# A four-layer conditional residual kernel: the top-2 layer's x blocks and down weights moved by DMAs that SyncE issues with addresses from registers

## The diff under test

SyncE gathers the blocks and the down weights by DMA: four DMAs (128 x 32) for a half tile, eight for a full one, and one (128 x 512) for the down weights, which now come from DRAM (`sk_dn`). The copies on GpSimd (`gather_x`, `gather_half`) and on ScalarE go. Each slot has a semaphore of its own, and the readers wait on it for 16 counts for each DMA.

```diff
+            def move_half(h):
+                cols = load_regs(sp, cols_of[0:1, QF + h * BT:QF + (h + 1) * BT], (NB - 1) * S)
+                if h >= GR:
+                    sp.wait_ge(gu_done, U_H + 2 * (h - GR) + 2)
+                for m in range(BT):
+                    sp.dma_start(half_x[h % GR][:, bass.ts(m, S)], xT[:, bass.ds(cols[m], S)]).then_inc(half_moved[h % GR], 16)
+            def move_x(t, j):
+                for half in range(2):
+                    cols = load_regs(sp, cols_of[0:1, bass.ds(t * BK + half * BT, BT)], (NB - 1) * S)
+                    for m in range(BT):
+                        sp.dma_start(slot_x[j][:, bass.ts(half * BT + m, S)],
+                                     xT[:, bass.ds(cols[m], S)]).then_inc(x_moved[j], 16)
+            def move_dn(t, j):
+                expert, = tile_experts(sp, t, 1)
+                sp.dma_start(slot_dn[j][:], sk_dn[:, bass.ds(expert * C0, C0), :]).then_inc(dn_moved[j], 16)
+            for t in range(SH_T):
+                sp.wait_ge(x_loaded[t], 16)
+            sp.wait_ge(pads_cleared, 2)
+            sp.wait_ge(tables_ready, 1)
+            for h in range(GR):
+                move_half(h)
             rows = PARTS * E
             sp.wait_ge(masked_split, 1)
             sp.dma_start(masked_dram[0:rows]...)
             sp.dma_start(masked_dram[rows], ident_bf[:])...
+            for j in range(2):
+                move_x(j, j)
+            for h in range(GR, NH):
+                move_half(h)
+            sp.wait_ge(dn_done, U_K - 2)
+            move_dn(0, 0)
+            sp.wait_ge(tile_x_split, 1)
+            move_x(2, 0)
+            sp.wait_ge(dn_done, U_K)
+            move_dn(1, 1)
+            for t in range(2, NF):
+                if t < NF - 1:
+                    sp.wait_ge(tile_x_split, t)
+                    move_x(t + 1, (t + 1) % 2)
+                sp.wait_ge(dn_done, C0 * t + (U_K - C0))
+                move_dn(t, t % 2)
...
-            def next_tile(t, j, first=False, gather=True):
-                if not first:
-                    expert, = tile_experts(pool, t, 1)
-                if gather:
-                    cols = load_regs(pool, cols_of[0:1, bass.ds(t * BK + BK, BX)], (NB - 1) * S)
+            def next_tile(t, j):
+                expert, = tile_experts(pool, t, 1)
                 split_tile_x(t, j)
-                if not first:
-                    split_up(t, j, expert)
-                if gather:
-                    gather_x(1 - j, cols, range(BX)).then_inc(x_filled, 1)
+                split_up(t, j, expert)
...
             def round_tile_x(t, j):
-                act.wait_ge(x_filled, t + 1)
+                act.wait_ge(x_moved[j], (t - j) * (8 * BK) + 16 * BK)
                 nc.scalar.activation(slot_x_hi[j], slot_x[j][:], ACT.Copy).then_inc(tile_x_rounded, 1)
...
-                    if c == 2 and gather:
-                        place = t * BK + (2 * BK + BX)
-                        cols = load_regs(act, cols_of[0:1, bass.ds(place, BK - BX)], (NB - 1) * S)
-                        act.wait_ge(tile_x_split, t + 1)
-                        for m in range(BX, BK):
-                            ins = nc.scalar.activation(slot_x[j][:, bass.ts(m, S)], xT[:, bass.ds(cols[m - BX], S)], ACT.Copy)
-                        ins.then_inc(x_filled_act, 1)
-                    if c == 1:
-                        act.wait_ge(dn_done, U_K - 2 if first else C0 * t + (U_K - C0))
-                        nc.scalar.activation(slot_dn[j][:].rearrange("p (c d) -> p c d", d=D),
-                                             skill_dn[:, bass.ds(experts[0] * C0, C0), :],
-                                             ACT.Copy).then_inc(dn_filled, 1)
...
             def unit_half(h, c):
                 if c == 0:
-                    pe.wait_ge(half_filled, h + 1)
+                    pe.wait_ge(half_moved[h % GR], 16 * BT * (h // GR + 1))
...
             def down_skill(t, j, c):
                 if c == 0:
                     pe.wait_ge(tile_out, t + (T_K - 1))
-                    pe.wait_ge(dn_filled, t + 1)
+                    pe.wait_ge(dn_moved[j], (t - j) * 8 + 16)
```

More of the change, by code:

```diff
@@ L278, in cond_resid_kernel @@
         tile_x_split = sem("tile_x_split")
-        dn_filled = sem("dn_filled")
-        x_filled_act = sem("x_filled_act")
+        dn_moved = [sem(f"dn_moved{j}") for j in range(2)]
+        x_moved = [sem(f"x_moved{j}") for j in range(2)]
         x_filled = sem("x_filled")
-        half_filled = sem("half_filled")
+        half_moved = [sem(f"half_moved{k}") for k in range(GR)]
         half_gu_filled = sem("half_gu_filled")
@@ L362, in _ @@
             sp.dma_start(l1_w[:], l1_dram).then_inc(l1_loaded, 16)
+            QF = NF * BK
+            def move_half(h):
[19 more added lines that the diff above has]
+                move_half(h)
             rows = PARTS * E
@@ L429, in _ @@
                     split_hidden(2 * i + j, j)
[L432 to L435, removed]
             def split_up(t, j, expert):
@@ L445, in split_tile_x @@
                                         ALU.subtract).then_inc(tile_x_split, 1)
-            def next_tile(t, j, first=False, gather=True):
-                if not first:
-                    expert, = tile_experts(pool, t, 1)
-                if gather:
-                    cols = load_regs(pool, cols_of[0:1, bass.ds(t * BK + BK, BX)], (NB - 1) * S)
-                split_tile_x(t, j)
-                if not first:
-                    split_up(t, j, expert)
-                if gather:
-                    gather_x(1 - j, cols, range(BX)).then_inc(x_filled, 1)
[L459 to L469, removed]
+            def next_tile(t, j):
+                expert, = tile_experts(pool, t, 1)
+                split_tile_x(t, j)
+                split_up(t, j, expert)
             for c in range(C0):
                 split_hidden((SH_T - 1) * C0 + c, c % 2)
[L472 to L478, removed]
+            pool.wait_ge(tables_ready, 1)
             split_tile_x(0, 0)
-            gather_x(1, tile_cols(pool, 1)).then_inc(x_filled, 1)
-            next_tile(1, 1, first=True)
-            with pool.Fori(1, NF // 2 - 1) as i:
+            split_tile_x(1, 1)
+            with pool.Fori(1, NF // 2) as i:
                 for j in range(2):
                     next_tile(2 * i + j, j)
-            next_tile(NF - 2, 0)
-            next_tile(NF - 1, 1, gather=False)
             def gather_l1(t, cols):
@@ L598, in half_tiles, with tile_skill @@
                         round_tile_x(0, 0)
-            def tile_skill(t, j, first=False, fill=True, gather=True):
-                experts = tile_experts(act, t, 2 if fill else 1)
+            def tile_skill(t, j, fill=True):
                 if fill:
+                    expert, = tile_experts(act, t + 1, 1)
                     act.wait_ge(gu_done, C0 * t + U_K)
-                    if not first:
-                        act.wait_ge(x_filled_act, t)
                     round_tile_x(t + 1, 1 - j)
-                    fill_hi(1 - j, experts[1])
+                    fill_hi(1 - j, expert)
                 for c in range(C0):
                     gelu(C0 * t + (U_K + c), c)
-                    if c == 2 and gather:
-                        place = t * BK + (2 * BK + BX)
-                        cols = load_regs(act, cols_of[0:1, bass.ds(place, BK - BX)], (NB - 1) * S)
-                        act.wait_ge(tile_x_split, t + 1)
-                        for m in range(BX, BK):
-                            ins = nc.scalar.activation(slot_x[j][:, bass.ts(m, S)], xT[:, bass.ds(cols[m - BX], S)], ACT.Copy)
-                        ins.then_inc(x_filled_act, 1)
-                    if c == 1:
-                        act.wait_ge(dn_done, U_K - 2 if first else C0 * t + (U_K - C0))
-                        nc.scalar.activation(slot_dn[j][:].rearrange("p (c d) -> p c d", d=D),
-                                             skill_dn[:, bass.ds(experts[0] * C0, C0), :],
-                                             ACT.Copy).then_inc(dn_filled, 1)
             half_tiles()
-            tile_skill(0, 0, first=True)
+            tile_skill(0, 0)
             tile_skill(1, 1)
@@ L630, in _ @@
                     tile_skill(2 * i + j, j)
-            tile_skill(NF - 2, 0, gather=False)
-            tile_skill(NF - 1, 1, fill=False, gather=False)
+            tile_skill(NF - 2, 0)
+            tile_skill(NF - 1, 1, fill=False)
             def fill_l1(q, expert):
@@ L1387, in four_l1 @@
                 for j in range(4):
-                    pe.wait_ge(x_filled, t + (NF + j))
+                    pe.wait_ge(x_filled, t + j)
                     pe.wait_ge(l1_filled, t + (j - 1))
@@ L1399, in _ @@
                 else:
-                    pe.wait_ge(x_filled, t + NF)
+                    pe.wait_ge(x_filled, t)
                 pe.wait_ge(l1_filled, t + 1)
```

## What the kernel has to compute

```python
rw = softmax(router_logits)                  # (B, E): 128 sequences, 8 experts
w, sel = top_k(rw, 2)
w = w / w.sum(-1)
dense_w = zeros((B, E)).at[arange(B)[:, None], sel].add(w)

def mlp(x, gate_w, up_w, down_w):            # 128 -> 512 -> 128
    return einsum('bsi,ih->bsh', gelu(x @ gate_w) * (x @ up_w), down_w)

out = sum over e of dense_w[:, e] * mlp(x, skill_gate[e], skill_up[e], skill_down[e])
x = x + out + mlp(x, shared_gate, shared_up, shared_down)
```

## Where the time went without the edit

| | |
|---|---|
| time, median of 3 runs | 354.06 us (352.34 to 354.83) |
| the profiled execution | 353.04 us, span 351.3 us |
| TensorE matmul (PE) busy | 338.4 us, 96% |
| VectorE (DVE) busy | 286.0 us, 81% |
| ScalarE (ACT) busy | 226.0 us, 64% |
| GpSimd (POOL) busy | 201.2 us, 57% |
| DMA queue of SyncE and ScalarE (q1) | 6798 packets, 18.05 MB, 14.7% of 16 engines' span |

### Its profile

How to read it: one execution, slowest core, us unless ns; L and a number is a source line. 1 busy time by engine, 2 the same in 40 slices (tenths; PEclk the granted TensorE clock), 3 DMA queues, 4 the chain that set the end, 5 groups by cost and what they waited for, 6 DMA issues and landing times.

```text
span 351.3 us, 10334 instructions
## 1 busy us (share of the span) xinstructions
PE 338.4 (96%) x2494; PEld 303.8 (86%) x2494; DVE 286.0 (81%) x827; ACT 226.0 (64%) x531; POOL 201.2 (57%) x566
## 2 busy tenths in 40 slices
PE   7899999979999999999999999999989999999996
PEld 6688777757989999999999999999979999997774
DVE  5978996999677988888888888889757988985554
ACT  4333332335557777777777777776578888857773
POOL 5566664759344777777777777775265552006530
PEclk9999999999999999999999999999999999999999
DMA  7999000004000000000000000001730000000113
GB/s 239 448 421 390 0 0 3 1 0 96 0 3 0 5 0 0 0 0 0 0 0 0 0 0 0 0 0 45 153 76 1 0 0 0 0 0 6 62 60 119
DMA packets 7106, 18.68 MB, mean 53 GB/s; under 512 B 3813, under 2 KB 4197, under 8 KB 6629
## 3 DMA queue, kind: packets, MB, share of 16 engines
q1 hardware_dynamic: 6798, 18.05, 14.7%
q10 hardware_dynamic: 288, 0.39, 0.3%
HBM read 15.52 MB, written 2.92 MB: 52 GB/s over the span
## 4 chain that ended last, share of the span: by engine, by line
PE 70%; POOL 3%; DVE 2%; issue 2%; POOLq 1%; ACT 0%; DVEq 0%
PE ps L1332 16%; PE ps L1279 9%; PE ps L1322 9%; PE ps L1323 9%; PE ps L1324 9%; PE ps L1286 4%; PE ps L1302 3%; PE ps L1428 2%; PE ps L1372 2%; PE ps L1313 1%; POOL late L491 1%; PE ps L1447 1%; PE ps L1437 1%; POOL hid_lo L415 1%; POOLq L316 1%
## 5 line engine op out<-in xcount | busy, mean ns | idle before, releaser
L1332 PE MATMUL ps<-hid_buf,slot_down 128*128 128x256 f32 x256 | 75.8, 379 | 0.0
L967 DVE TENSOR_TENSOR hid_buf<-ps,act_buf 128x256 f32<-128x256 f32 x142 | 56.4, 415 | 22.9 <-ACT act_buf L586 21.1
L415 POOL TENSOR_TENSOR hid_lo<-hid_buf,hid_hi 128x512 fp32r<-128x512 f32 x32 | 45.4, 1419 | 28.9 <-DVE hid_hi L884 28.9
L586 ACT ACTIVATE act_buf<-ps 128x256 f32<-128x256 f32 x142 | 50.5, 377 | 16.9 <-PE ps L1324 7.7
L538 ACT ACTIVATE act_buf<-ps 128x512 f32<-128x512 f32 x32 | 19.1, 598 | 48.4 <-PE ps L1205 48.4
L1322 PE MATMUL ps<-x_hi,slot_hi 128*128 128x256 f32 x128 | 47.5, 371 | 0.8 <-DVE slot_lo L961 0.8
L1322 PE MATMUL ps<-x_hi,shared_hi 128*128 128x256 f32 x128 | 47.7, 373 | 0.0
L989 DVE SCALAR_TENSOR_TENSOR x<-ps,w_skill,x 128x32 f32 x256 | 45.6, 239 | 0.4 <-PE ps L1332 0.4
L434 POOL COPY slot_x<-arena 128x32 f32 x196 | 45.1, 277 | 0.2 <-issue 0.2
L444 POOL TENSOR_TENSOR x_lo<-slot_x,x_hi 128x256 fp32r<-128x256 f32 x32 | 23.8, 745 | 37.3 <-ACT x_hi L566 37.3
L1279 PE MATMUL ps<-late,slots 128*128 (+1 forms) x304 | 41.9, 282 | 1.8 <-POOL late L491 1.6
(11 more groups left out here) (221 smaller groups left out, 873.7 us busy)
## 6 DMA issues: line engine op xcount, KB each, us to landing
skill_gu<-in_skill_gate_up_dram SPq DMA_DIRECT2D x1, 4096.0 KB, 15.9
l_w<-in_l_dram SPq DMA_DIRECT2D x1, 3092.0 KB, 27.6
skill_gu<-masked_weight SPq DMA_DIRECT2D x3, 768.0 KB
arena<-in_x_dram SPq DMA_DIRECT2D x8, 256.0 KB, 5.7
arena<-in_skill_down_dram SPq DMA_DIRECT2D x1, 2048.0 KB, 20.7
out_dram<-l_w SPq DMA_DIRECT2D x7, 256.0 KB, 2.0
masked_weight<-arena SPq DMA_DIRECT2D x1, 768.0 KB, 5.0
arena<-in_l_dram SPq DMA_DIRECT2D x1, 576.0 KB, 6.7
```

Of the source, the lines that this page charges most:

```text
L415: nc.gpsimd.tensor_tensor(hid_lo[:, j, :], wide_hid[:, j, :], hid_hi[:, j, :].bitcast(F32), ALU.subtract).then_inc(hid_split, 1)
L586: nc.scalar.activation(act_buf[:, q, :], ps[:, G_BANK + q, 0:UNIT], ACT.Gelu_apprx_tanh).then_inc(act_done, 1)
L967: V.tensor_tensor(hid_buf[:, q, :], ps[:, G_BANK + q, UNIT:2 * UNIT], act_buf[:, q, :], ALU.mult).then_inc(hid_ready, 1)
L1332: T.matmul(ps[:, Y_BANK + 1 - j, 0:KC], slot_dn[j][:, bass.ts(c, D)], hid_buf[:, c, :], start=c == 0, stop=c == C0 - 1).then_inc(dn_done, 1)
```

## Timing with the edit

Change in run time: +20.7%.

| | before | after |
|---|---|---|
| time, median | 354.35 us (352.34 to 354.83) | 427.59 us (425.97 to 427.94) |
| the profiled execution | 353.04 us, span 351.3 us | 427.24 us, span 425.6 us |
| TensorE matmul busy | 96% | 86% |
| ScalarE busy | 226.0 us | 195.0 us |
| GpSimd busy | 201.2 us | 154.7 us |

The kernel became slower by a ratio of 1.2067 (95% interval 1.2018 to 1.2117), 73 us. ScalarE and GpSimd shed 31 and 46 us of work, as the diff says, and the time went the other way.

A forecast was written before the change was run, and what follows sets the result against it. TensorE was taken to bound the top-2 stage at 4.57 us per tile, until SyncE at 5.1 became slowest. About 30 tiles times 0.5 us gave 16 us, plus one or two at the entry: 371 us, range 353 to 402.

The forecast's parts named there:

- That TensorE bounds the stage: Top-2 stage: TensorE, busy 8.00 of 8.00 us, sets 4.57 us per tile; 1.4 us GpSimd and 0.98 us ScalarE savings win nothing.
- That SyncE becomes the slowest and its lead is soon gone: Full tiles: SyncE needs 4.7 to 5.9 us per tile against 4.57, its lead used up after a tile or two.
- The price of an issue: SyncE per full tile: 0.42 to 0.56 us per DMA issue, so nine issues take 3.8 to 5.0 us.
- the middle of 4.7 and 5.9: SyncE's time per full tile, issues plus 0.9 us of register loads, with the middle put at 5.1 us.
- The entry: Stage start: 16 x issues, 7 to 9 us, stand ahead of the fifth half tile's blocks, costing one or two us.
- The strongest way to the other side: Full tiles: 0.4 us issues hide register loads, SyncE stays under 4.57 us, time 353.5 us; within 1% given 0.22.

## Review

### Why the prediction had the side right and the size wrong

**The main cause.** SyncE became the slowest member of the loop. Nine DMAs per tile, issued one by one, and three register loads take it 6.62 us in most tiles and 6.68 in the mean, and TensorE needs 4.57. Thirty periods of 2.11 us more are 63.3 of the 73.2 us; most of the rest is lost at the entry to the stage. With the eight x DMAs of a tile made into one with a fixed address, of the same bytes in the same 128-byte pieces (always of the same columns, so the routing is left out), the kernel took 355.1 us in place of 427.6; with eight DMAs at fixed addresses, without their register loads, 403.7; with four of the eight blocks left to GpSimd, and the half tiles' blocks too, 355.6.

**That TensorE bounds the stage, so that relief for GpSimd and ScalarE is worth nothing: right.** TensorE was busy 8.00 of 8.00 us in the stage before. With the down weights alone moved by DMA ScalarE lost its 32 copies, and the time was 355.3 us against 354.4; with all of the copies gone and a tile's x in one DMA it was 355.1.

**That SyncE becomes the slowest and its lead is soon gone: right.** After the change ScalarE waits for x in 29 of 32 tiles, 115.9 us, and SyncE's queue waits only three times for the stage's other engines. The Trainium skill, "Perfetto Trace Analysis", section What "DMA-bound" means, has such a case: the bound can be the issuing engine's sequencer, recognised by a track solid with DMA slices, whose span is the making of descriptors. The trace agrees on the bound: issues fill 4.4 of a period of 6.62 us, the rest are register instructions and gaps of 0.03 to 0.05 us, and the chain of waits runs through them. It does not show that the pieces set an issue's length, as one of 1024 pieces took 0.63 us and one of 128 took 0.52. The Trainium skill goes on in that section that large descriptors are then what matters. Here the measurement differs: the pieces stayed at 128 bytes, the issues went from eight to one and their register loads went, and the loss vanished.

**The price of an issue: the step that failed.** I took 0.42 to 0.56 us from loads at the start of the kernel, which move 2 KB and more per partition from DRAM, for issues of 32 columns from SBUF to SBUF. These start 0.62 to 0.64 us apart. Eight of them and the down weights' 0.34 make 5.4 us, where I had 3.8 to 5.0 for nine. The three register loads with the gaps beside them took 0.33, 0.39 and 0.47 us, 1.2 in place of 0.9. Together 6.6 us where I had 5.1 as the middle and 5.9 as the most. Since only what lies above 4.57 us counts, 1.5 us more in a sum of 5 made the loss per tile four times as large, 2.05 us for 0.5. The range, up to 402 us, was cut from the same prices (5.9 us per tile gives some 396 us) and so did not hold the time. There was a slip in the sum besides: the middle of 4.7 and 5.9 is 5.3 and not 5.1, which would have given some 377 us. And one row had been read too coarsely: the 0.56 us was the mean of seven loads, of which the trace before shows four at 0.43 us and the last three at 0.61 to 0.71, closer to the price that came.

**Whether the address from a register makes an issue dear: no.** With eight x DMAs at fixed addresses the kernel took 403.7 us, in one run. The issues stayed 0.64 us apart; the gain of 24 us came from the register loads that went (0.71 us per tile, 22 us in 31 tiles) and from an entry 2 to 4 us shorter.

**The entry: right in kind, five times too small.** I gave one or two us for the 16 x issues that stand ahead of the fifth half tile's blocks, which I put at 7 to 9 us. They took 11.97 us, from 85.75 on. TensorE waited 7.3 us for those blocks, until 101.86. During that wait its granted clock fell from 1.00 (96 to 97 us) to 0.50 (98 to 107 us), the lower of its two levels, 1.2 GHz in place of 2.4: eight half-tile matmuls took 2.07 us in place of 1.06, and by the starts of the half tiles that cost some 3 us until it rose again. With the half tiles' blocks back on GpSimd the wait and the low clock there were gone and the kernel took 419.1 us (one run), 8.5 less. Among the full tiles the clock fell again at times (0.95 in the mean from 113.4 to 313.9 us); that did not set the time there, as SyncE waited for nothing.

**The strongest way to the other side** was an issue at 0.4 us with the register loads hidden behind it. Neither held: the issues stood 0.62 to 0.64 us apart and the loads added 1.2 us. The condition itself, SyncE under 4.57 us, is the right one: the runs with fewer issues met it and stood at 355 us.

**What stays open.** Why an issue in a row takes 0.62 to 0.64 us here and one of down weights 0.34 us: no run changed the source from SBUF to DRAM with the rest kept, or put pauses between the x issues. The runs with few issues were still 0.3 to 0.6% slower than the kernel before, the one with a single x DMA within its interval (0.9999 to 1.0061). Part of that goes with the granted clock: the kernel before took 352.5 to 353.3 us where its mean was 1.00 and 354.0 to 355.0 at 0.995, and the kernel with a single x DMA took 354.6 to 355.2 at 0.995. In the run with the down weights alone on DMA the load of the masked weights is issued at 245.63 us in place of 244.03, behind the last down weights, and TensorE waits 2.9 us for it; that may be another part, but it wasn't isolated.

### What to carry to other kernels

An engine that issues DMAs is a worker with a time per tile like the others, and it appears in no busy row: count its issues and register loads per tile, price them by the spacing of issues of the same kind that follow one another, read one by one and not as the mean of a merged row, and set the sum against the period of the slowest engine. A copy taken off an engine that isn't the limit wins nothing, and moved as many small DMAs it can make a new limit. If blocks must be moved by DMA, reduce the number of issues first; here their pieces could stay small.

### What the runs showed of the hardware that was not expected

- One DMA of 1024 pieces of 128 bytes held SyncE 0.63 us, and one of 128 such pieces mostly 0.49 to 0.60: the price was that of the issue, not of the pieces.
- A register address made an issue no dearer: the issue took 0.52 us and a register instruction of 0.04 stood before it, against 0.60 with a fixed address, and both kinds start 0.64 us apart. What sets this common pace was not tried.
- 128 KB from SBUF to SBUF in 128-byte pieces landed in 3.2 us, and 16 KB in 1.7 (medians).
